# Grouped attention: results turned to tokens on TensorE and divided there, and the loads of query rows shared by two queues

### What does this kernel compute?

```python
H, KVH, HD, LAT, WIN = 16, 4, 8, 32, 32

def sdpa(q, k, v, mask):
    scores = jnp.einsum('bhqd,bhkd->bhqk', q, k) / np.sqrt(HD).astype(np.float32)
    scores = jnp.where(mask, scores, jnp.float32(-1e+30))
    probs = jax.nn.softmax(scores, axis=-1)
    return jnp.einsum('bhqk,bhkd->bhqd', probs, v)
...
def global_latent_attn(x, wq, w_kv_down, w_k_up, w_v_up, wo):
    ...
    q, k = (qk_norm(q), qk_norm(k))
    k, v = (repeat_kv(k), repeat_kv(v))
    i = jnp.arange(x.shape[1])
    causal = i[:, None] >= i[None, :]
    return merge_heads(sdpa(q, k, v, causal)) @ wo
...
x = x + global_latent_attn(rmsnorm(x, norm1_w), g_wq, g_kv_down, g_k_up, g_v_up, g_wo)
x = x + local_gqa_attn(rmsnorm(x, norm2_w), l_wq, l_wk, l_wv, l_wo)
```

### What was edited?

A unit's results no longer go through memory. For each tile of queries TensorE transposes the four groups' results to tokens (turn), VectorE takes the reciprocal of the sums and multiplies (in token layout both stand in one partition), TensorE transposes the divided tile back (back, four or five tiles to a PSUM bank), VectorE copies it to the packed tile, and the output projection (add) follows. All of these are side steps, placed 3, 4 and 5 rounds behind the tile they follow, also across the border of units. The result tile holds four tiles in turn rather than a unit. PSUM banks 4 and 5 are cleared once at the start. ScalarE's five steps of transfers, the inversion and the division are gone. Of the nine transfers of query rows of a unit GpSimd begins six, after it has made the parts; SyncE begins three and the nine of keys. Preparation of the last unit begins in round 6 of unit 5 rather than round 0 of unit 6.

```diff
...
@@ -1534,18 +1534,28 @@
                  ("lengths", 0), ("values", 0), ("spread", 0), ("spread", 2), ("spread", 1)]
         return sorted(first + [(r, (kind, v, n)) for r, (kind, n) in zip(at, names)], key=lambda x: x[0])
     side = {u: {r: [] for r in range(len(rounds_of(u)))} for u in range(U)}
-    beside_of = {0: [(1, 2)], 1: [(2, 2), (3, 25)], 2: [(4, 2)], 4: [(5, 2), (6, 19)], 6: [(7, 0)]}
+    beside_of = {0: [(1, 2)], 1: [(2, 2), (3, 25)], 2: [(4, 2)], 4: [(5, 2), (6, 19)], 5: [(7, 6)]}
     preps = {u: [v for v, _ in beside_of.get(u, [])] for u in range(U)}
+    first_side, last_side = [x for _, x in steps(0)], []
+
+    def put(at, x):
+
+        u = [w for w in range(U) if base[w] <= at][-1]
+        (side[u][at - base[u]] if at < base[U] else last_side).append(x)
+
     for u in range(U):
-        if u:
-            late = 15 if GA_UNITS[u][0] == 0 else 9
-            side[u][late].append(("add", u - 1, 0))
-            side[u][late + 1].append(("add", u - 1, 1))
         for v, first in beside_of.get(u, []):
             for r, x in steps(v):
-                side[u][first + r].append(x)
-    first_side = [x for _, x in steps(0)]
-    last_side = [("add", U - 1, 0), ("add", U - 1, 1)]
+                put(base[u] + first + r, x)
+    groups = lambda u: [range(0, 4), range(4, 8)] if GA_UNITS[u][0] == 0 else [range(0, 5), range(5, 10), range(10, 11)]
+
+    for u in range(U):
+        for n, group in enumerate(groups(u)):
+            for t in group:
+                put(base[u] + rounds_of(u).index((t, t)) + 3, ("turn", u, t))
+            put(base[u] + rounds_of(u).index((t, t)) + 4, ("back", u, n))
+            for half_no in {0: {0: [0], 1: [1]}, 1: {0: [], 1: [0], 2: [1]}}[GA_UNITS[u][0]][n]:
+                put(base[u] + rounds_of(u).index((t, t)) + 5, ("add", u, half_no))
     order = first_side + [x for u in range(U) for r in range(len(rounds_of(u))) for x in side[u][r]] + last_side
     place = {x: n for n, x in enumerate(order)}
     prep_no = {v: n for n, v in enumerate([0] + [v for u in range(U) for v in preps[u]])}
@@ -1556,10 +1566,7 @@
         return 1 + sum(GA_UNITS[w][0] != GA_UNITS[w - 1][0] for w in range(1, u + 1))
 
     scratch = [nc.dram_tensor(f"ga_scratch{u}", [2, PARTS, P, T], BF16, kind="Internal").ap() for u in range(U)]
-    packed_d = nc.dram_tensor("ga_packed", [P, T], F32, kind="Internal").ap()
-    sums = nc.dram_tensor("ga_sums", [4, 4 * T], F32, kind="Internal").ap()
-    ratio = nc.dram_tensor("ga_ratio", [16, T], F32, kind="Internal").ap()
-    wide = nc.dram_tensor("ga_wide", [P, T], F32, kind="Internal").ap()
+    tile_of = [(u, t) for u in range(U) for t in range(tiles(u))]
     halves = [slice(i * BLK, (i + 1) * BLK) for i in range(HALVES)]
     with ExitStack() as ctx:
         sb = lambda n, shape, dt=F32: c.sb(ctx, "gq_" + n, shape, dt)
@@ -1594,14 +1601,17 @@
         k6 = sb("k6", [P, 2, 4, T], BF16)
         v = sb("vb", [P, 3, 11, 4, 9])
         pt = sb("pt", [P, 2, 4, BLK])
-        ot = sb("otb", [P, GQ, T])
+        ot = sb("otb", [P, 4, GQ, P])
+        over = sb("over", [P, GQ, 4])
+        div = sb("divb", [P, 10, P])
         packed = sb("packed", [P, T])
-        sm = sb("smb", [P, P])
-        rs = sb("rsb", [P, T])
+        rs = sb("rsb", [P, P])
         block = ctx.enter_context(nc.Block())
         here = lambda u: slice(GA_UNITS[u][1] * T, (GA_UNITS[u][1] + 1) * T)
         rows_sem = [s["gq_rows0"], s["gq_rows1"]]
-        LOADS, ROWS_IN = 16, 18 * 16
+        prow_sem = [s["gq_prow0"], s["gq_prow1"]]
+        LOADS, ROWS_IN, PROWS_IN = 16, 12 * 16, 6 * 16
+
         bank = lambda n: ps[:, 6 + n % 2, :]
         scores_done = lambda u: 4 * base[u + 1]
 
@@ -1643,8 +1653,9 @@
                 for r in range(9):
                     sp.dma_start(k6[8 * r:8 * r + 8, u % 2, :, :],
                                  scratch[u][1, r % 3, 0:32].rearrange("(h e) t -> e h t", e=8)).then_inc(rows_sem[u % 2], 16)
-                    sp.dma_start(q6[8 * r:8 * r + 8, u % 2, :, :],
-                                 scratch[u][0, r // 3].rearrange("(h e) t -> e h t", e=8)).then_inc(rows_sem[u % 2], 16)
+                    if r < 3:
+                        sp.dma_start(q6[8 * r:8 * r + 8, u % 2, :, :],
+                                     scratch[u][0, r // 3].rearrange("(h e) t -> e h t", e=8)).then_inc(rows_sem[u % 2], 16)
 
             parts_out(0)
             rows_in(0)
@@ -1653,6 +1664,8 @@
                 rows_in(u)
             for sem in rows_sem:
                 sp.wait_ge(sem, ROWS_IN * U // 2)
+            for sem in prow_sem:
+                sp.wait_ge(sem, PROWS_IN * U // 2)
 
         @block.gpsimd
         def _(pool):
@@ -1714,12 +1727,22 @@
                 for m, i in enumerate((0, 2, 1)):
                     split(u, i, m)
 
+            def rows(u):
+                pool.wait_ge(s["gq_out"], 16 * 9 * (prep_no[u] + 1))
+                if u >= 2:
+                    pool.wait_ge(s["gq_st"], scores_done(u - 2))
+                for r in range(3, 9):
+                    pool.dma_start(q6[8 * r:8 * r + 8, u % 2, :, :],
+                                   scratch[u][0, r // 3].rearrange("(h e) t -> e h t", e=8)).then_inc(prow_sem[u % 2], 16)
+
             factor(0)
             parts(0)
+            rows(0)
             for u in range(U):
                 for w in preps[u]:
                     factor(w)
                     parts(w)
+                    rows(w)
 
         @block.tensor
         def _(pe):
@@ -1776,8 +1799,19 @@
                     last = nc.tensor.matmul(out[0:rows, :], spread[:, n, 0:rows], length, start=True, stop=True,
                                             tile_position=(64, 0))
                 elif kind == "add":
-                    pe.wait_ge(s["gq_ot"], u + 1)
+                    pe.wait_ge(s["gq_free"], place["back", u, (n, n + 1)[run]] + 1)
                     last = nc.tensor.matmul(out, wo[:, run, :], packed[:, halves[n]], start=True, stop=True)
+                elif kind == "turn":
+                    no, nq = out_no[u] + n, queries(u, n)[1]
+                    pe.wait_ge(s["gq_o"], no + 1)
+                    for g in range(GQ):
+                        last = nc.tensor.transpose(out[0:nq, P * g:P * g + P], ot[:, no % 4, g, 0:nq], c.ident[:, :])
+                elif kind == "back":
+                    group = groups(u)[n]
+                    pe.wait_ge(s["gq_free"], place["turn", u, group[-1]] + 1)
+                    for t in group:
+                        (q0, nq), first = queries(u, t), queries(u, group[0])[0]
+                        last = nc.tensor.transpose(out[:, q0 - first:q0 - first + nq], div[0:nq, (out_no[u] + t) % 10, :], c.ident[0:nq, 0:nq])
                 last.then_inc(s["gq_side"], 1)
 
             def scores(u, r, j):
@@ -1816,6 +1850,7 @@
             back = None
             for u in range(U):
                 pe.wait_ge(rows_sem[u % 2], ROWS_IN * (u // 2 + 1))
+                pe.wait_ge(prow_sem[u % 2], PROWS_IN * (u // 2 + 1))
                 for r in range(len(rounds_of(u))):
                     for j in range(4):
                         scores(u, r, j)
@@ -1840,39 +1875,10 @@
                     act.wait_ge(s["gq_side"], place["spread", older, 1] + 1)
                 nc.scalar.activation(length, bank(place[x])[low, :], ACT.Sqrt, bias=eps12[low, 0:1]).then_inc(s["gq_sd"], 1)
 
-            def results(u, step):
-
...
             root(("lengths", 0, 0))
             for u in range(U):
-                steps_at = (1, 3, 6, 8, 10) if GA_UNITS[u][0] == 0 else (1, 2, 4, 6, 7)
                 for r, (t, k) in enumerate(rounds_of(u)):
                     R = base[u] + r
-                    if u and r in steps_at:
-                        results(u - 1, steps_at.index(r))
                     nk, nq = keys(u, k)[1], queries(u, t)[1]
                     for j in range(4):
                         n = 4 * R + j
@@ -1884,16 +1890,15 @@
                     for x in side[u][r]:
                         if x[0] == "lengths":
                             root(x)
...
         @block.vector
         def _(dve):
             link = LocalChain(c, dve, "gq_link")
             dve.wait_ge(s["gq_w"], 16 * LOADS)
             nc.vector.memset(eps12[:, :], 1e-12)
+
+            for n in (4, 5):
+                nc.vector.memset(ps[:, n, :], 0.0)
             for run in range(2):
                 nc.vector.tensor_scalar(wq[:, run, :, :], wq[:, run, :, :], nw[:, run:run + 1], None, ALU.mult)
             nc.vector.tensor_scalar(wd[:, :], wd[:, :], nw[:, 0:1], None, ALU.mult)
@@ -1970,43 +1975,38 @@
                     if run:
                         link(nc.vector.tensor_tensor(c.xt[:, mine], c.xt[:, mine], c.xnt[:, mine], ALU.add))
                     dve.sem_inc(s["gq_done"], 1)
+                elif kind == "turn":
+                    no, nq = out_no[u] + n, queries(u, n)[1]
+                    turned = out[0:nq, :].rearrange("p (g j x) -> p g j x", g=GQ, j=4)
```

(34 more changed lines are left out.)

### Where does the old version spend its time?

How to read it: one execution, slowest core, us unless ns; L and a number is a source line. 1 busy time by engine, 2 the same in 40 slices (tenths; PEclk the granted TensorE clock), 3 DMA queues, 4 the chain that set the end, 5 groups by cost and what they waited for, 6 DMA issues and landing times. The chain is left out here.

```text
span 5010.6 us, 58920 instructions
## 1 busy us (share of the span) xinstructions
PE 3785.2 (76%) x21157; PEld 1618.6 (32%) x21185; DVE 2638.4 (53%) x5675; ACT 1947.9 (39%) x4050; POOL 731.9 (15%) x788
## 2 busy tenths in 40 slices
PE   4799999689999985999847878746755315677677
PEld 1122222155555552444311222213532202333334
DVE  4787688255555542444411213214685677666674
ACT  0576677556666662222125554422311001211110
POOL 1223322233333330000011211110000000000000
PEclk6899999899999997999868888867976556778678
DMA  2232231210001000000023432430000000000000
GB/s 68 70 67 61 47 81 39 69 24 17 17 18 25 17 17 34 0 1 0 17 32 50 78 64 56 76 59 24 0 1 7 20 1 0 1 1 1 0 1 18
DMA packets 85777, 147.41 MB, mean 29 GB/s; under 512 B 20578, under 2 KB 36490, under 8 KB 83298
## 3 DMA queue, kind: packets, MB, share of 16 engines
q1 hardware_dynamic: 71234, 116.33, 11.2%
q10 hardware_dynamic: 7104, 18.35, 1.5%
q0 software_dynamic: 7168, 9.19, 0.7%
HBM read 105.40 MB, written 26.21 MB: 26 GB/s over the span
## 5 line engine op out<-in xcount | busy, mean ns | idle before, releaser
L679 DVE TENSOR_REDUCE fa_mx<-ps 128x2 f32<-128x1024 f32 x512 | 600.4, 1218 | 158.7 <-PE ps L554 156.5
L649 ACT ACTIVATE fa_pt<-ps 128x512 f32<-128x512 f32 x1024 | 534.6, 603 | 190.2 <-PE ps L575 187.9
L1882 ACT ACTIVATE gq_pt<-ps 128x512 f32<-128x512 f32 (+2 forms) x752 | 367.5, 583 | 475.2 <-PE ps L1794 328.1
L575 PE MATMUL ps<-fa_q,fa_k 75*128 75x512 bf16 x1024 | 317.8, 393 | 9.9 <-ACT fa_pt L649 5.4
L1794 PE MATMUL ps<-gq_q,gq_k 72*128 72x512 bf16 (+2 forms) x752 | 246.9, 403 | 80.7 <-DMA gq_q<-ga_scratch 68.0
L584 PE MATMUL ps<-fa_pt,fa_vt 128*9 128x512 f32 x2048 | 275.1, 610 | 0.5 <-ACT fa_otb L638 0.4
L1981 DVE TENSOR_SCALAR gq_otb<-ps 128x384 f32<-128x384 f32 (+2 forms) x76 | 45.4, 603 | 436.4 <-PE ps L1809 341.4
L1793 PE MATMUL ps<-gq_far,gq_eye 128*128 128x384 bf16 (+2 forms) x276 | 113.0, 412 | 191.1 <-DMA gq_q<-ga_scratch 105.4
L2904 POOL TENSOR_TENSOR ls_mzb<-ls_mtb,ls_diag 128x512 f32<-128x512 f32 x8 | 10.1, 1263 | 1598.0 <-DVE ls_mtb L3033 1598.0
L1108 ACT ACTIVATE wa_sm<-ps,wa_nmx,wa_qsc 128x128 f32<-128x128 f32 x512 | 226.4, 465 | 0.4
L554 PE MATMUL ps<-fa_km,fa_qm 64*128 64x512 bf16 x1024 | 173.9, 406 | 64.0 <-DVE fa_mx L679 37.0
(11 more groups left out here) (438 smaller groups left out, 7378.0 us busy)
## 6 DMA issues: line engine op xcount, KB each, us to landing
gq_q<-ga_scratch SPq DMA_DIRECT2D x72, 256.0 KB
fa_q<-fa_scratch SPq DMA_DIRECT2D x144, 64.0 KB
fa_k<-fa_scratch SPq DMA_DIRECT2D x144, 64.0 KB
fa_qm<-fa_scratch SPq DMA_DIRECT2D x256, 32.0 KB
fa_km<-fa_scratch SPq DMA_DIRECT2D x256, 32.0 KB
fa_rs<-fa_ratio POOLq DMA_DIRECT2D x128, 64.0 KB, 2.5
wa_vlow<-wa_v SPq DMA_DIRECT2D x16, 512.0 KB, 4.4
fa_scratch<-fa_qp SPq DMA_DIRECT2D x24, 256.0 KB, 2.9
```

Source lines behind the costliest of these rows:

```text
L575: nc.tensor.matmul(ps[:, 4 + n % 3, :], k[0:KROWS, h, t * P:(t + 1) * P], q[0:KROWS, h, i * BLK:(i + 1) * BLK], start=True, stop=True).the ...
L649: nc.scalar.activation(pt[:, rr % 2, j, :], ps[:, 4 + n % 3, :], ACT.Exp, scale=scale).then_inc(s["fa_exp"], 1)
L679: nc.vector.tensor_reduce(mx[:, G % 2, t, 2 * two:2 * two + 2, i], pair(at), AX, ALU.max, negate=True).then_inc(s["fa_dve"], 1)
L1882: nc.scalar.activation(pt[0:nk, R % 2, j, 0:4 * nq], ps[0:nk, n % 4, 0:4 * nq], ACT.Exp, scale=float(8) ** -0.5).then_inc(s["gq_exp"], 1)
```

### How long did it take before?

| What | Value |
|---|---|
| Time, median of 3 runs | 5009.7 us (4999.62 to 5015.61) |
| Profiled execution: time, span | 5012.44 us, 5010.6 us |
| Mean granted TensorE clock | 0.846 of full speed |
| TensorE matmuls busy | 3785.2 us (76%) |
| VectorE busy | 2638.4 us (53%) |
| ScalarE busy | 1947.9 us (39%) |
| GpSimd busy | 731.9 us (15%) |

### What was expected?

TensorE was taken to set the pace in the grouped attention, waiting between units. The sum was 5010 - 87 - 20 - 110 - 20 + 53 + 30 = about 4855 us, expected between 4790 and 4930.

### What happened to the run time?

New time over old: 0.9701, so faster.

The kernel after took 4858.6 us (median of 3 runs, 4855.49 to 4862.23) against 5009.7 us; the ratio is 0.9701, with a 95% interval of 0.9674 to 0.9729. The two profiled spans differ by 153.8 us. Of these 143.7 us lie in the grouped attention, from the first spread matmul to the next norm (2503.81 to 3421.64 us before, 2494.27 to 3268.36 us after); 9.5 us lie ahead of it, where nothing was changed: over the eight kernels profiled here the stretch begins anywhere between 2489.65 and 2503.81 us. So the stretch is what has to be explained.

What follows compares the result with a forecast made beforehand.

Steps and rivals of the forecast that it cites:

- ScalarE's queue no longer holds the exponentials: Grouped attention: result transfers in ScalarE's stream start exponentials 87.4 us late, TensorE behind them; nearly all, 87 us, goes.
- The end: After the last unit, 25.1 us pass until the divided results are there; some 20 us of it goes.
- Rows: TensorE's 173.4 us of waits for units' key and query rows: 60 us stay, a gain of about 110.
- a second queue should bring the 2.9 MB of a unit in about 30 us: Loads of a unit's rows: about 30 us with two queues rather than some 52 with one at 55 GB/s.
- A higher granted clock: TensorE in grouped attention: fewer gaps spare it stretches at a lower granted clock, perhaps 20 us gained.
- Transposes: 380 added TensorE transposes at about half of the listed 273 ns cost 53 us, all on TensorE's path.
- Stalls by the trip to VectorE and back: Turns go to VectorE and back through two shared PSUM banks: 30 us of new stalls, mostly in short local rounds.
- the way to a slower kernel: Second queue brings no bandwidth, rows' waits grow, each turn and back stalls about 2.5 us: about 5050 us; slower 0.04.

### Why was the prediction right, and which terms were off?

4855 us was forecast and 4858.6 measured. Main cause: the change takes TensorE's waits out of the grouped attention. There TensorE stood idle 303.6 us before and 142.6 after: 95.6 us of waiting behind ScalarE's exponentials are gone, the waits for rows fell by 65 us and the idle time at the end by some 20. The stretch became 143.7 us shorter. No part of the change does most of it. Results turned on TensorE, alone, shorten the stretch by 68.5 us (57 us of the kernel by the medians); the second queue (GpSimd begins six of the nine query loads), alone on the kernel before, by 65.8 us (57 us too); preparing the last unit early is worth 19 to 28 us of the stretch (29 to 39 by the medians).

- *ScalarE's queue no longer holds the exponentials: 87 us.* Right: TensorE's waits for ScalarE went from 95.6 us to none.
- *The end: 20 us.* Right: from the last value matmuls to the norm 36.0 us before, 16.2 after.
- *Rows: 110 us less waiting, of 173.* Too large: 65 us less, 108.5 us stay. The step that failed is "a second queue should bring the 2.9 MB of a unit in about 30 us": the first load took 36.3 us, because the two queues had all sixteen DMA engines busy for only part of it (share 1.04, then 0.54). By an estimate from these figures, six us more at each of four waits are some 24 of the 45 us. The sum also left out that shorter units hide less of a load: with the results' part alone the waits for rows rose from 173.4 to 204.4 us. Against that base the two parts on rows took away 96 us. The last unit's preparation moved by five rounds and not six (from round 6 of the 11 of the unit before).
- *A higher granted clock: 20 us.* Too small: matmuls other than transposes took about 37 us less, counted from start to start, at a mean granted clock of 0.88 instead of 0.78.
- *Transposes: 53 us, all on the path.* The size is right: counted from start to start they take 54 us of TensorE. That all of it lies on the path isn't borne out: making all of them twice lengthened the stretch by 21 us, while TensorE's busy time rose by 33 and its waits for rows fell by 11.5. Work put ahead of a wait for a transfer is partly paid by that wait.
- *Stalls by the trip to VectorE and back: 30 us.* Too large: waits on VectorE at the new turns, backs and projections come to about 10 us. What wasn't foreseen is that GpSimd, which issues transfers between its own steps, makes TensorE wait 19.2 us for the squares of later units; the two together are near the 30. With SyncE issuing all rows the wait for GpSimd was gone; on the kernel before with the second queue alone it was 23.4 us.

The total was close because these errors cancel, and in part by luck: the gain on rows was put 45 us too high, the waits for ScalarE gave 9 and the shorter matmuls 17 us more than forecast, and 9.5 of the 151 us lie ahead of the stretch, where nothing was changed. What the forecast named as the way to a slower kernel, a second queue that brings no bandwidth, did not come: 110 GB/s with both, 59 with one. The price of 5050 us for it was too low by its own terms: with the gains of 87 and 20 us eaten by longer waits for rows, 53 us of transposes and 2.5 us at each of 76 turns come to more than 5200.

### What carries over to other kernels?

When an engine waits in turn for several things, price them together: a wait that is taken away shortens the time in which the next transfer is hidden (204 instead of 173 us for rows), and work that is added is partly paid out of that wait (21 us for 33 us more of busy TensorE). A transfer issued from an engine that also computes is a step in that engine's order; look for what stands behind it (19 us of waiting for GpSimd here). Before a second queue is counted as twice the bandwidth, read the share of DMA engines that one queue keeps busy, and for how much of a load the share with both stays above it (1.04 for 15 of 36 us here).

### What did the hardware show that was not expected?

Loads into 8 partitions, eighteen of them queued on SyncE, kept about half of the DMA engines busy: share 0.54 at 59 GB/s through most of the first load, both before and in the changed kernel with all rows put back on SyncE. GpSimd's loads of the same shape did not stay on one half: with all query rows on GpSimd its queue reached 102% of the sixteen engines. After the change, from 2530 to 2535 us and from 2545 to 2550 us (queue, packets, MB, share of 16 engines):

```profile
q0 software_dynamic: 227, 0.41, 76.2%
q1 hardware_dynamic: 85, 0.15, 28.2%
...
q1 hardware_dynamic: 143, 0.23, 30.6%
q0 software_dynamic: 117, 0.15, 23.4%
```

Read as two halves, GpSimd's queue (q0) first has one and shares the other with SyncE's (q1), 76% to 28%; later both share one half, 23% and 31%, and the other stands empty. The Trainium skill, "DMA: Bandwidth & Descriptors", section "Why a DMA increments its semaphore by 16 and not by 1", says that a transfer runs on the largest number of engines up to 16 that divides the slowest dimension of both sides, so 8 here; the shares of 0.54 are near the half that this gives. It adds that a hardware queue takes the lowest-numbered engines and GpSimd's queue the next ones in turn; the shares fit this, but no row here names single engines.

By that reading it is an estimate that 2112 KB of a unit's rows fall on one half and 768 KB on the other after the change (SyncE's nine loads of 64 KB and three of 256 KB with three of GpSimd's six, and GpSimd's other three). The bytes are less tidy than the shares: one half moved 51 to 59 GB/s under one queue, and 75 to 77 GB/s in the windows where both queues fed it at a share of 0.54. Why two queues get more out of the same half was not tried.
